# Two transformer layers on one core: the eight steps of a pass in another order, turned probabilities ahead of the next scores

**Profiler page.** One profiled execution on the slowest core, in us unless ns is written; L12 is line 12 of the kernel. 1 busy time (PEld: TensorE's weight loads), 2 busy tenths in 40 slices (PEclk: granted clock), 3 DMA queues, 4 the chain that ended last, 5 costly groups with the idle time before them and its releaser, 6 DMA issues.

```text
span 428.8 us, 7744 instructions
## 1 busy us (share of the span) xinstructions
PE 338.1 (79%) x2686; PEld 291.1 (68%) x2686; DVE 263.6 (61%) x666; ACT 224.2 (52%) x449; POOL 221.7 (52%) x282
## 2 busy tenths in 40 slices
PE   2864697559887989798979897989798969872753
PEld 2643596449867887687868786878697858862732
DVE  3790364246576858664869486948694961482564
ACT  2361256427654865567466746674666565172141
POOL 4265326482734673756467655765576367345041
PEclk9985589879998999879998999999999988997685
DMA  7912200202030212031311220123110001101001
GB/s 217 397 38 54 78 2 1 56 24 70 13 57 26 70 15 55 25 87 21 55 27 43 58 53 36 38 64 64 26 37 10 11 2 42 15 0 37 11 1 49
DMA packets 33182, 21.28 MB, mean 50 GB/s; under 512 B 26328, under 2 KB 28024, under 8 KB 32760
## 3 DMA queue, kind: packets, MB, share of 16 engines
q1 hardware_dynamic: 32856, 20.21, 18.3%
q10 hardware_dynamic: 288, 0.59, 0.4%
HBM read 14.58 MB, written 2.10 MB: 39 GB/s over the span
## 4 chain that ended last, share of the span: by engine, by line
PE 27%; DVE 23%; issue 13%; POOL 13%; ACT 12%; DVEq 1%; SPq 1%; DMA 0%; POOLq 0%; ACTq 0%
PE ring L399 11%; POOL h_s L1186 5%; DVE diff L768 5%; DVE den L776 4%; PE p_s L399 3%; ACT w L1009 3%; ACT h_s L1008 3%; PE p_v L463 3%; DVE neg_max L761 2%; DVE ysum L791 2%; ACT prob L957 2%; PE p_t L442 2%; POOL rstd L1205 2%; PE p_s L425 2%; ACT ysum L1014 2%
## 5 line engine op out<-in xcount | busy, mean ns | idle before, releaser
L776 DVE TENSOR_REDUCE den<-prob 128x8 f32<-128x616 f32 x64 | 50.2, 785 | 50.1 <-ACT prob L957 49.9
L761 DVE TENSOR_REDUCE neg_max<-p_s 128x4 f32<-128x308 f32 x128 | 56.1, 471 | 32.1 <-PE p_s L399 27.7
L957 ACT ACTIVATE prob<-diff 128x616 f32<-128x616 f32 x64 | 45.8, 716 | 51.2 <-DVE diff L768 51.1
L966 ACT ACTIVATE prob_t<-p_t 128x640 f32<-128x640 f32 x64 | 45.0, 702 | 42.7 <-PE p_t L442 42.4
L1186 POOL TENSOR_TENSOR h_s<-w,h_s 128x512 fp32r<-128x512 f32 x32 | 40.9, 1280 | 39.8 <-ACT w L1009 39.8
L399 PE MATMUL ring<-w_s,h_s 128*128 128x256 f32 x384 | 50.5, 284 | 13.0 <-POOL h_s L1186 13.0
L399 PEld LDWEIGHTS ring<-w_s,h_s 128*128 128x128 f32 x384 | 46.2, 188 | 14.8 <-POOL h_s L1186 14.8
L768 DVE TENSOR_TENSOR diff<-p_s,neg_max 128x308 f32<-128x308 f32 x128 | 54.6, 468 | 0.0
L442 PE MATMUL p_t<-ident,prob 128*128 128x128 f32 x320 | 48.0, 283 | 6.6 <-ACT prob L957 6.6
L425 PE MATMUL p_s<-m_bias,ident_b 128*128 128x308 bf16 x128 | 41.8, 326 | 13.8 <-DMA k_bd<-k_s 8.2
L399 PE MATMUL ring<-xn_s,w_s 128*128 128x256 f32 x384 | 49.2, 284 | 0.0
(11 more groups left out here) (103 smaller groups left out, 653.3 us busy)
## 6 DMA issues: line engine op xcount, KB each, us to landing
x_t<-in_x_t SPq DMA_DIRECT2D x7, 512.0 KB, 4.0
k_bd<-k_s SPq DMA_DIRECT2D x56, 38.5 KB, 2.2
v_bd<-in_v SPq DMA_DIRECT2D x8, 256.0 KB, 2.9
w<-in_w SPq DMA_DIRECT2D x2, 1024.0 KB, 9.7
x_n<-in_x_n SPq DMA_DIRECT2D x8, 256.0 KB, 2.7
out<-o_n SPq DMA_DIRECT2D x7, 256.0 KB, 2.0
k_bd<-k_s SPq DMA_DIRECT2D x64, 19.2 KB, 1.9
rows<-in_rows SPq DMA_DIRECT2D x1, 1024.0 KB, 10.2
```

Of the source, the lines that this page charges most:

```text
L761: dve.tensor_reduce(neg_max[:, n * BH:(n + 1) * BH], four[:, n], AX_X, ALU.max, negate=True)\
L776: dve.tensor_reduce(den[:], prob[qt][:, 0:FLAT].rearrange("p (h k) -> p h k", h=HH), AX_X, ALU.add)\
L957: act.activation(prob[u % QT][:, 0:FLAT], diff[:].rearrange("p h k -> p (h k)"), ACT.Exp, scale=SCALE[layer]).then_inc(prob_ready[layer], 1)
L966: act.activation(prob_t[half][:, :, qt * P:(qt + 1) * P], pt_blocks, ACT.Copy).then_inc(prob_t_ready[layer], 1)
```

**Old kernel.**

| | before |
|---|---|
| time, median of 3 runs | 430.77 us (428.38 to 433.46) |
| the profiled execution's own time | 430.73 us |
| span of the profile | 428.8 us |
| TensorE matmul busy | 338.1 us (79%), 2686 instructions |
| TensorE weight loads busy | 291.1 us (68%) |
| VectorE busy | 263.6 us (61%) |
| ScalarE busy | 224.2 us (52%) |
| GpSimd busy | 221.7 us (52%) |
| granted TensorE clock, mean | 0.893 |

**Task.**

```python
def layer0(value, key, query, mask):              # value = key = ctx, query = x
    v, k, q = (a.reshape(B, -1, 16, 16) @ w for a, w in ((value, wv), (key, wk), (query, wq)))
    scores = where(mask == 0, -1e20, einsum("bqhd,bkhd->bhqk", q, k))
    attn = softmax(scores / sqrt(256))
    out = einsum("bhqk,bkhd->bqhd", attn, v).reshape(B, 256, 256)
    x = layernorm(out @ w_out + b_out + query, g1, beta1)
    ff = relu(x @ w_ff1 + b_ff1) @ w_ff2 + b_ff2   # 256 -> 1024 -> 256
    return layernorm(ff + x, g2, beta2)

def layer1(query, key, value, mask):              # query = layer0's output, key = value = ctx
    q, k, v = split(query @ W_Q.T), split(key @ W_K.T), split(value @ W_V.T)
    scores = where(mask == 1, -1e9, q @ k.T / sqrt(16))
    out = (softmax(scores) @ v) merged @ W_O.T + query
    return layernorm(out, gamma, beta)
```

**Change tried.** The eight steps of a pass keep their unit but hold other work. In each step TensorE now runs `turn` of the last unit and then `scores` of the next, where it ran `scores` first. The second `ff2` row group moves to the last step and the first to the sixth step; the norm between the layers and the query product of layer 1 move from the end of the pass that made `ff2` to the first three steps of the pass after it; the last projection, the projection of layer 0 and the low parts of the attention stand in other places, GpSimd's `attention` is split in two functions, and the order of the three PSUM banks follows (`ITEMS`). `ff2_rows` now waits for all four low parts of the hidden layer at once. At the start, the folded shift of `w1` is made in one piece, and some waits for the large `rows` load become waits for the small `cols` load.

From the four bodies only the lines that the change adds, and lines around them, are shown; what it removes there stands in the kernel above.

```diff
@@ -59,7 +59,7 @@
 EPS = 1e-5
 SCALE = (1.0 / float(E) ** 0.5, 1.0 / float(HD) ** 0.5)
-XT0, KV1, G0, G1, G2, G3, R0, K0, R1, PROJ1, PROJ0, XT1, Q = ITEMS = range(13)
+KV1, XT0, G0, XT1, G1, Q, G2, G3, PROJ1, K0, R0, PROJ0, R1 = ITEMS = range(13)
 def nth(batch, per, k=0):
...
@@ -497,11 +498,8 @@
                 last.then_inc(x_t_mm[n], 1)
             def ff2_rows(b, o, qt):
+                pe.wait_ge(h_split, nth(b, FC // 2, FC // 2 - 1))
                 for c in range(FC):
-                    if qt == 0 and c % 2 == 0:
-                        pe.wait_ge(h_split, nth(b, FC // 2, max(c // 2, 1)))
                     last = products(o[:, qt * E:(qt + 1) * E], lambda l: h_s[:, l, c, qt * P:(qt + 1) * P],
                                     lambda r: w2_s[:, r, c, :], c == 0, c == FC - 1)
                 last.then_inc(ff2_mm, 1)
...
@@ -557,69 +555,99 @@
             def body(i, b, f, l, t):
                 if t is not None:
                     turn(1, t, 3)
+                if b is not None:
+                    scores(0, b, 0)
                 if b == 0:
                     pe.wait_ge(ld_wout, 32)
                     pe.wait_ge(wv_bd_ready, 1)
                     for c in range(EC):
                         last = pe.matmul(ring[1][:, c * E:(c + 1) * E], wv_bd[:], w_out[:, c, :], start=True, stop=True)
                     last.then_inc(wvout_mm, 1)
                 if f == 0:
                     pe.wait_ge(ld_qo1w, 32)
+                    pe.wait_ge(shift_ready, 1)
                     fold_shift(wq1, beta2c, range(EC), bank(i, KV1))
                 if l is not None:
                     if l == 0:
                         pe.wait_ge(ld_kv1w, 32)
+                    pe.wait_ge(y_ready[1], nth(l, QT, 0))
                     keys_and_values_1(l, bank(i, KV1))
+                if f is not None:
+                    turn_rows(0, f, bank(i, XT0))
                 if t is not None:
                     values(1, t, 1)
                 if b is not None:
+                    turn(0, b, 0)
                     scores(0, b, 1)
+                if f is not None:
                     if f == 0:
                         pe.wait_ge(w1_b_ready, EC)
+                        pe.wait_ge(k_b_ready[0], nth(b, 1))
+                    else:
+                        pe.wait_ge(y_ready[1], nth(l, QT, QT - 1))
+                    pe.wait_ge(xn_b_ready[0], nth(f, 1))
                     ff1(f, 0, bank(i, G0))
+                if l is not None:
+                    pe.wait_ge(k_b_ready[1], nth(l, 1))
+                    turn_rows(1, l, bank(i, XT1))
+                if f is not None:
                     ff1(f, 1, bank(i, G1))
                 if b is not None:
+                    turn(0, b, 1)
                     scores(0, b, 2)
+                if l is not None:
+                    pe.wait_ge(xn_b_ready[1], nth(l, 1))
+                    if l == 0:
+                        pe.wait_ge(wq1_b_ready, EC)
+                    if f is not None:
+                        pe.wait_ge(h_ready, nth(f, FC, 1))
+                    query_1(l, bank(i, Q))
+                if b is not None:
+                    values(0, b, 0)
+                if b is not None:
+                    turn(0, b, 2)
+                    scores(0, b, 3)
+                if b == 0:
+                    pe.wait_ge(ld_cols, 16)
+                    pe.wait_ge(ld_w1, 16)
+                    pe.wait_ge(wvout_b_ready, 1)
+                    fold_shift(w1, beta1c, range(FC), ring[1])
                 if f is not None:
                     if f == 0:
                         pe.wait_ge(shift_ready, 2)
                     ff1(f, 2, bank(i, G2))
+                    pe.wait_ge(h_ready, nth(f, FC, 3))
                     ff1(f, 3, bank(i, G3))
+                if b is not None:
+                    turn(0, b, 3)
+                if l is not None:
+                    scores(1, l, 0)
+                if t is not None:
+                    if t == 0:
+                        pe.wait_ge(wo1_b_ready, 1)
+                    pe.wait_ge(q_b_ready, nth(l, EC, EC - 1))
+                    project(1, t, bank(i, PROJ1))
+                if b is not None and b + 1 < B:
+                    if f is not None:
+                        pe.wait_ge(h_ready, nth(f, FC, 5))
+                    keys_0(b + 1, bank(i, K0))
+                if b is not None:
+                    values(0, b, 1)
+                if l is not None:
+                    turn(1, l, 0)
+                    scores(1, l, 1)
                 if f is not None:
                     if f == 0:
                         pe.wait_ge(w2_b_ready, 2)
@@ -627,58 +655,23 @@
                 if l is not None:
+                    turn(1, l, 1)
                     scores(1, l, 2)
+                if b is not None:
                     if t is not None:
                         pe.wait_ge(y_ready[2], nth(t, 1))
+                    project(0, b, bank(i, PROJ0))
+                if l is not None:
+                    values(1, l, 0)
+                if l is not None:
+                    turn(1, l, 2)
+                    scores(1, l, 3)
+                if f is not None:
+                    if b is not None and b + 1 < B:
+                        pe.wait_ge(k_b_ready[0], nth(b + 1, 1))
+                    ff2_rows(f, bank(i, R1), 1)
             iterations(body)
             turn(1, B - 1, 3)
...
@@ -831,13 +824,14 @@
                     shifted(0, b, 0)
                 if b == 0:
                     low_part(w_vout_s, ring[1][:], wvout_a_ready, 1, wvout_b_ready)
+                if l is not None:
+                    sum_and_stats_1(l, 1, bank(i - 1, R1))
+                    low_part(k_s[1], bank(i, KV1)[:, E:E + EC * KEYS], k_a_ready[1], nth(l, 1), k_b_ready[1])
                 if f is not None:
                     low_part(xn_s[0], bank(i, XT0)[:], xn_a_ready[0], nth(f, 1), xn_b_ready[0])
                 if f == 0:
+                    dve.wait_ge(shift_mm, 2)
                     dve.tensor_copy(q_shift, bank(i, KV1)[:, 0:EC]).then_inc(shift_ready, 1)
                 if b is not None:
@@ -845,11 +839,14 @@
                     shifted(0, b, 1)
                 if l is not None:
                     bias_of(1, l)
+                    low_part(xn_s[1], bank(i, XT1)[:], xn_a_ready[1], nth(l, 1), xn_b_ready[1])
                 if b is not None:
                     inverse_sums(0, b, 1)
                     shifted(0, b, 2)
+                if l is not None:
+                    low_query(l, bank(i, Q))
                 if b is not None:
...
@@ -858,56 +855,48 @@
                 if b == 0:
                     for c in range(EC):
                         low_scaled_weight(w1_s, w1, g1c, c, w1_a_ready, w1_b_ready)
+                    dve.wait_ge(shift_mm, 1)
+                    dve.tensor_tensor(h_shift, ring[1][:, 0:FC], b_ff1c, ALU.add).then_inc(shift_ready, 1)
                 if b is not None:
                     inverse_sums(0, b, 3)
                 if l is not None:
                     shifted(1, l, 0)
                 if t is not None:
                     dve.wait_ge(proj_mm[1], nth(t, 1))
                     dve.wait_ge(x2_res_ready, nth(t, 2, 1))
                     residual_sum(2, t, bank(i, PROJ1), x2_res[t % 2])
                     statistics(2, t)
+                if b is not None and b + 1 < B:
+                    low_part(k_s[0], bank(i, K0)[:, 0:EC * BANKS * KEYS], k_a_ready[0], nth(b + 1, 1), k_b_ready[0])
+                if l is not None:
+                    inverse_sums(1, l, 0)
+                    shifted(1, l, 1)
+                if f == 0:
+                    for c in range(EC):
+                        low_scaled_weight(wq1_s, wq1, g2c, c, wq1_a_ready, wq1_b_ready)
+                if l is not None:
+                    inverse_sums(1, l, 1)
+                    shifted(1, l, 2)
                 if b is not None:
                     dve.wait_ge(proj_mm[0], nth(b, 1))
                     dve.wait_ge(xres_ready, nth(b, 1))
                     residual_sum(0, b, bank(i, PROJ0), x_n)
                     statistics(0, b)
+                if b is not None and b + 1 < B:
+                    bias_of(0, b + 1)
+                if l is not None:
+                    inverse_sums(1, l, 2)
+                    shifted(1, l, 3)
+                if f is not None:
+                    sum_and_stats_1(f, 0, bank(i, R0))
             iterations(body)
...
@@ -1026,14 +1015,6 @@
                 if t is not None:
                     copy_turned(1, t, 3)
                 if l is not None:
                     act.wait_ge(kv1_mm, nth(l, 1))
                     if l > 0:
@@ -1042,10 +1023,20 @@
                     if l > 0:
                         act.wait_ge(k_bd_moved[1], 16 * HH * l)
                     high_part(k_s[1], bank(i, KV1)[:, E:E + EC * KEYS], k_a_ready[1])
+                if b is not None:
+                    exponential(0, b, 0)
+                if b == 0:
```

(116 more changed lines are left out.)

110 lines of the change are left out of this document (11 added, 99 removed).

**Effect.** The changed kernel takes 400.87 us (median of 4 runs, 400.24 to 400.92) against 430.84 us before (428.38 to 433.46): a ratio of 0.93, 95% interval 0.9244 to 0.9356, so it is 7% faster. The profiled execution has a span of 399.0 us at a mean granted clock of 0.943, against 428.8 us at 0.893.

What follows compares the result with a forecast made beforehand. TensorE was taken to bound the kernel, at 43.3 us a full pass. About 4.5 us of waits closed less some 2 us of new stalls, 2.5 us times seven full passes, 17 us, gave 413 us, between 398 and 434.

Steps and rivals of the forecast that it cites:

- 17 us forecast: Whole run: the net gain, 2.5 us times seven full passes; faster by over 1% was given a chance of 0.72.
- a cost of about 2 us a pass in new stalls: TensorE ahead of turn: stalls of about 1 us where ScalarE or VectorE first does other work, some 2 us a pass.
- The loop: Turn, scores, second maximum, differences and exponential through TensorE, VectorE and ScalarE: 4 us against steps of 4 to 5 us.
- the wait of 2.71 us: TensorE ahead of the turned norm, taken as the norm between the layers: 2.71 us a pass, to close nearly whole.
- The wait ahead of the rest of ff2: TensorE: 1.52 us a pass, 13.0 us over the run, to close nearly whole as ff2 starts later after ff1.
- 4.5 us closed: Each full pass: the waits ahead of the turned norm and the rest of ff2 close nearly whole, about 4.5 us.
- 2 us new: Each full pass: new TensorE stalls from the tighter loop with turn ahead of scores, some 2 us.
- 2.5 us net: Each full pass: the gain left from about 4.5 us of closed waits after some 2 us of new stalls.
- seven full passes: Whole run: the number of passes by which the net gain of 2.5 us was multiplied, giving 17 us.
- that overlap: Drain: the keys' wait of 8.2 us overlaps the late norm and query, counted as no gain and no loss.

**Why the prediction held, and which of its steps did not.**

The prediction was 413 us, between 398 and 434 us; measured were 400.87 us against 430.84 us before. The direction held and the time lies in the range, but the size was little more than half (17 us forecast, 30.0 us measured).

**The main cause of the gain, as far as the runs show it, is where the second row group of ff2 stands: its 2.9 us of matmuls now fill the eighth step, which before held only about 1.5 us of matmuls besides scores and turn.** VectorE and ScalarE need about as long for every unit, whatever TensorE has in the step: sums 0.78, reciprocal 0.20, copy 0.23, two maxima 0.94 and two differences 0.94 us on VectorE and 0.72 us for the exponential between them, 3.8 us, and more where a norm's statistics stand in between. Two steps of the kernel before, the sixth and the eighth, took TensorE 3.1 us each (207.56 to 210.69 us and 216.12 to 219.24 us in the trace of before). With the row group moved out of the eighth step into the seventh, ahead of the projection of layer 0, the kernel took 424.13 us, so 23.3 us of the 30.0 us hang on its place; with scores ahead of turn the same edit cost 23.4 us (416.03 against 392.68 us).

The 23.3 us have two parts. The seventh step is then too long and the eighth too short: VectorE stood still 2.92 us for the projection, and TensorE then 2.50 us instead of 0.47 us for the exponential. And two VectorE copies of 0.23 us fell beside GpSimd operations and took 1.13 and 1.29 us, with new waits of 0.79 and 0.93 us behind them. These two waits are 1.7 of the 3.3 us that a pass lost, so an estimate from them is that some 10 of the 23.3 us go through the copies and not through the length of the steps. The row group had stood in the fifth step before the change, not in the seventh, and what its move is worth on the kernel before was not run; nor was the other row group, which went to the sixth step.

**A second cause is not separated: the order of VectorE's list.** The kernel before took up the projection of layer 0 5.1 us after it was made, the kernel after 0.04 us. That is not the work of the two row groups. The delay was 4.8 us with turn put first in the kernel before and 4.5 us with the norm moved late, both with VectorE's old order there, and under 0.05 us in the middle passes of every kernel with the new order, the two with an empty eighth step among them. In the old order 5.0 us of other work stood between the shift of a unit and the projection's sum. No run moved that sum alone, so its share of the rest of the gain is open; it is the nearest reason for the end of the 2.71 us wait ahead of the norm's transposes, which did not come back when the row group left the eighth step.

**Turn ahead of scores is a loss.** The prediction reckoned it as a cost of about 2 us a pass in new stalls, and that held in sign: with scores put first again the kernel took 392.68 us, 8.2 us less, and turn first alone made the kernel before 2.4% slower, some 10 us (440.61 us). With scores first, about 1 us of matmuls can run during the 0.72 us exponential; with turn first TensorE waits for its end. In size the step missed both ways: a middle pass holds 0.78 + 1.50 + 0.47 = 2.75 us ahead of turn in place of the 2 us forecast, but the price in time was only 0.9 us a pass (40.7 against 39.8 us), since with scores first other waits come back in part. The loop was also set against steps of 4 to 5 us, where two steps of the kernel before took 3.1 us.

**The late norm is no gain by itself.** The norm between the layers and the query, moved to the next pass on the kernel before, gave 453.77 us, and 437.84 us with GpSimd's list in the new order. What it can be good for is that it frees the eighth step for ff2 and lets ff2 end late; that was not run apart. The prediction said that the wait of 2.71 us was that of the norm between the layers. That was read wrongly: it stands at the head of a pass and belongs to the norm behind layer 0's attention. The other norm waited only 0.35 us in that pass, and 0.90 us after the change. The wait of 2.71 us closed all the same, but by luck as far as the forecast goes: the norm behind layer 0's attention is now ready at 242.78 us, 4.0 us before TensorE turns it. The wait ahead of the rest of ff2 closed as forecast (13.0 to 1.1 us over the run).

**The sum of a middle pass was right by two errors that cancel.** Forecast was 4.5 us closed less 2 us new, 2.5 us net; measured were 2.4 us a pass over six passes. The old waits went nearly whole, but 3.65 us of new ones came, 0.90 us of them ahead of a norm, so in the pass taken as an example idle time fell only by 0.88 us (4.58 to 3.70). Another 1.25 us came from the clock, which the prediction did not count; over the six passes it was 6.4 us from faster matmuls and 8.2 us from less idle time. Behind a wait of 2.71 us eight matmuls of 128x77 took 1.83 us, and with no wait 1.01 us. These are the two levels, 1.2 and 2.4 GHz, and the granted clock of the pass went from 0.96 to 1.00. The Trainium skill, "TensorE: Matmul & The Clock Gate", section Part 1: The HAM clock gate, says that the lower level is the array's default and that activity releases it; the trace agrees, since the slow matmuls stand behind a pause. A pause of this size did not always bring them: behind one of 2.70 us in the next pass of the same kernel the eight matmuls took 1.01 us. The prediction also took the sum of a pass seven times; only five of the ten passes are full, and the six between the markers gave 14.5 us.

**The step that missed is the filling.** The prediction counted seven full passes and nothing for the stretch ahead of them; 13.1 us of the 29.8 us between the two profiles came before the first keys and values of layer 1 (94.0 against 80.9 us), and 10.2 us before the third pass starts. The second pass has no layer 1 to cover waits. From its start to the first keys and values the kernel before stood still for 14.8 us (among it 2.94 and 1.78 us for norms, 2.92 us for the low part of the attention, 3.29 us ahead of the keys and values) and the kernel after for 6.1 us. Another 2.7 us are the transposes and the query product (1.04 and 1.68 us) that left this pass; the granted clock up to that point was 0.90 instead of 0.82. Those transposes and that product now run in the last pass, beside the making of the keys' blocks. TensorE had waited 8.2 us for these blocks there; now it waits there for the norm, its low part and the query's low part instead, 1.78 + 1.41 + 1.49 = 4.7 us, and the draining did not grow but fell by 2.2 us. The prediction had seen that overlap and counted it as neither gain nor loss; it was the place into which the work of the second pass went. No single part brings the filling's gain: the late norm on the kernel before brought 3.3 us of it, and taking the row group out of the eighth step gave back only 1.1 us (82.1 us). The rest was not split further.

**What to carry to other kernels.**

Where one engine needs the same time for every unit of a pipeline and another fills its steps with loose work, spread the fillers so that every step is at least as long as that time; total busy time says nothing of this, and the sign is one engine idle in a long step and the other in the short step behind it. Where an engine takes up a result microseconds after it was made and is busy meanwhile, look first at what its own list puts ahead of it. Ahead of a dependent operation put the one whose input is ready first (the scores of the next unit ahead of the turn of the last), and judge a bundle of moves by its parts: here one part lost 8 us inside a gain of 30. Work that must be exposed somewhere belongs where another wait is exposed already.

**What the runs showed of the hardware.**

A copy on VectorE from SBUF to SBUF (`rden_b`, 128x128) takes 0.23 us, but beside GpSimd it took up to 1.37 us; its sum over 64 copies rose from 18.3 to 30.7 us with the new order, and to 40.7 us with the second row group of ff2 in the seventh step. Two copies in VectorE's timeline of the kernel after:

```profile
214.80 1.21 DVE L777 COPY rden_b<-rden 128x128 f32<-128x128 f32 x1
...
225.32 0.23 DVE L777 COPY rden_b<-rden 128x128 f32<-128x128 f32 x1
```

GpSimd's timeline of the same kernel beside the first of them:

```profile
214.63 1.29 POOL L1173 TENSOR_TENSOR h_s<-w,h_s 128x512 fp32r<-128x512 f32 x1
```

The long copy began 0.17 us after GpSimd's operation and ended 0.1 us after it; beside the short one GpSimd was idle. GpSimd's operation kept its 1.29 us, and VectorE's differences, which read PSUM, kept 468 ns in the mean in both kernels. The Trainium skill, "SBUF — State Buffer", "SBUF: two separate sides", says that a GpSimd operation and a VectorE operation in a mode that uses two ports take the shared ports as an exclusive lock for a whole instruction; if the copy runs in such a mode, these rows agree. No run took the long copies away. An estimate from the middle pass of the kernel after: the waits of turn of 0.78 us at 218.35 us and of 1.50 us at 224.28 us each stand behind such a copy (1.21 us at 214.80 us, 1.03 us at 220.90 us), and with copies of 0.23 us there some 1.6 us of them would go, about 4% of the pass.
